# Two attentions of a fused kernel: scores from fp32 rows in row tiles instead of stacked bf16 parts

## The chip, the cores and the metric

The kernel runs on the 8 cores of one Trainium2 chip, the same program on every core. Its time is the device time of the slowest core in microseconds (us). A measurement of this kernel can tell a difference of some 0.2% from none.

## The reference

A chain of eight layers over 8 batches of 512 tokens with 128 features; the change lies in two of them. Both are softmax attentions with 16 heads of 8 features, one without and one with a causal mask:

```
q = (x @ wq + bq) * 8 ** -0.5     # 16 heads of 8 features
k = x @ wk + bk
v = x @ wv + bv
s = q @ k.T  (+ causal mask in layer 3)
p = exp(s - max(s)) / sum(exp(s - max(s)))
out = (p @ v) @ wo + bo + residual
```

Layer 1 (a1 in the code) sees all 512 keys and is followed by a norm and a mixture of experts; layer 3 (a3) is causal and is followed by a norm and a feed-forward layer.

## The kernel before

From layer 1 on each core owns one batch: 512 tokens as four tiles of 128 (TPG), features on partitions in `XT` [128, 512]. `attention` is called twice, with causal False and True.

**Heads and groups.** The 16 heads (AH) are four groups (HG) of four (JH). Work runs in stages: in stage s `S.first(s)` is the group whose row maxima are found, `S.second(s)` = s - LAG the group that is scored, exponentiated and summed. LAG is 2, so there are 7 stages: 0 and 1 with maxima alone, 2 and 3 with both, 4 and 5 with scores alone, 6 with what is left.

**Precision by stacking.** Scores want more than bf16. `attention` projects q and k with fp32 weights (L1371, L1372), splits each in three bf16 parts on VectorE and ScalarE (L1484 to L1488, L1520 to L1532), and SyncE's `stack` (L1336) copies the parts by DMA, 6 transfers for q and 6 for k, to 48 partition rows of `Qs` and `Ks` [128, 16 heads, 512] in bf16. Then one bf16 matmul over 128 rows is a score of nearly fp32 precision. TensorE waits for all 12 before its first score (semaphore `stacked`). The rows between are zero-filled in the mixtures of experts before: by ScalarE (L868) and by `clear_stacks` on GpSimd (L1287).

**Maxima.** `maxima(a, b)` (L1394) gives 16 matmuls per stage, one per head and query tile, 128 queries by all keys (by the keys up to the tile's end in a3, and there a bf16 matmul with `mnQ` adds the mask, L1396). Each goes to the next bank of a ring of three (banks 4, 5, 7; `RB`), where VectorE takes the row maximum (L1556) and frees the bank. After the last of a stage GpSimd splits the 16 columns of maxima in three bf16 parts, TensorE transposes them (L1449), VectorE copies them out (L1561), and SyncE writes them to three rows of `Qs` (L1350): `Ks` holds -1 there, so a score comes out less its maximum. The score of a group waits for that transfer (`mrows`).

**Scores and values.** `scores(kt, pair)` (L1411, mask L1413 in a3) writes two heads, keys on partitions, to two of banks 0 to 3; ScalarE exponentiates the pair (L1502) to `Pb`; `values(kt, group)` (L1428) multiplies by V, with a column of ones for the sum, for four heads in four column tiles of bank 6 (`OB`). At the end of a group ScalarE copies the bank out (L1509), TensorE turns it back to tokens ("ot", L315), and VectorE divides (L1568, L1570). The last stage joins all and multiplies by wo.

**Order.** Every engine's order is written by hand: TensorE's in `stage(s)`, the ring's in `Stages.ring`. Engines run in order, so what stands behind a wait on one engine waits too. An fp32 matmul shows in the trace as two records (two LDWEIGHTS, two MATMUL), an fp32 transpose as one.

Of the kernel before, what the change touches and what calls it, by code (L numbers as in the profile page):

```python
# [6 lines left out]
ALU = mybir.AluOpType  # L7
ACT = mybir.ActivationFunctionType
# [68 lines left out]
def fused_macaron_kernel(nc, x_in, w_in, e_in, s_in, q_in, own_in, out):  # L77


    with ExitStack() as ctx:  # L80
# [15 lines left out]
        env = dict(NT=NT, PS=PS, e_in=e_in, s_in=s_in, nc=nc, X=X, XN=XN, XT=XT, MV=MV, W=W, w=w, banks=banks)  # L96
# [20 lines left out]
        mixture_of_experts(own, "m0", clear="all")  # L117
# [3 lines left out]
        mixture_of_experts(own, "m1", clear="maxima")  # L121
# [643 lines left out]
def mixture_of_experts(env, name, clear=None):  # L765
# [4 lines left out]
    with ExitStack() as ctx:  # L770
# [31 lines left out]
        zeroed, cleared = sem("zeroed"), sem("cleared")  # L802
        own, added, measured = sem("own"), sem("added"), sem("measured")
        block = ctx.enter_context(nc.Block())
        gate_bank, up_bank, select_bank = (lambda n: banks[n % 2]), (lambda n: banks[2 + n % 2]), (lambda n: banks[4 + n % 2])
# [45 lines left out]
        def _(act):  # L851
# [13 lines left out]
            if clear == "all":  # L865
                for stack in (env["Qs"], env["Ks"]):
                    rest = stack[64:P].bitcast(F32).rearrange("p h n -> p (h n)")
                    act.activation(rest, w("zeros")[64:P].to_broadcast([P - 64, AH * N // 2]), ACT.Copy)  # L868
# [355 lines left out]
Q_REPEATS = [(0, 3), (1, 2), (2, 1)]  # L1224
ROWS = HD * sum(n for _, n in Q_REPEATS)
QROWS = ROWS + 3
HG = 4
JH = AH // HG
TWO_MINUS_ONES = float(np.uint32(0xBF80BF80).view(np.float32))


class Stages:


    LAG = 2
# [30 lines left out]
def attention_tiles(env, ctx):  # L1266
# [3 lines left out]
    return dict(Qs=sb("Qs", [P, AH, N], BF16), Ks=sb("Ks", [P, AH, N], BF16), Va=sb("Va", [P, TPG, AH * 32]))  # L1270


def clear_stacks(pool, env, first, cleared):

    Qs, Ks, Va = env["Qs"], env["Ks"], env["Va"]
    flat = lambda t: t.bitcast(F32).rearrange("p h n -> p (h n)")
    values = Va[:, :, :].rearrange("p t c -> p (t c)")
    jobs = [(flat(Qs[32:64]), 0.0)]  # L1280
    if first:
        jobs += [(flat(Ks[32:64]), TWO_MINUS_ONES), (values, 0.0),
                 (values.rearrange("p (k c) -> p k c", c=32)[:, :, HD:HD + 1], 1.0)]
    for n, (rows, value) in enumerate(jobs):
        if n:
            pool.wait_ge(cleared, n)
        pool.memset(rows, value).then_inc(cleared, 1)  # L1287


def attention(env, name, causal):  # L1290

    nc, X, XN, XT, MV, PS, w, banks, Qs, Ks, Va = (env[k] for k in ("nc", "X", "XN", "XT", "MV", "PS", "w", "banks", "Qs", "Ks", "Va"))
    S = Stages
    sfx = name[-1]
    with ExitStack() as ctx:
        sb, sem = phase(nc, ctx, name)
        Pb = sb("Pb", [P, 2, JH, N])
        qf, kf, qrest, krest = (sb(n, [P, N]) for n in ("qf", "kf", "qrest", "krest"))
        qparts, kparts = (sb(n, [P, 3, N], BF16) for n in ("qparts", "kparts"))
# [9 lines left out]
        q_step, k_step = sem("q_step"), sem("k_step")  # L1309
        v_ready = sem("v_ready")  # L1310
        stacked = sem("stacked")
        full = sem("full")
        free = sem("free")
        split = sem("split")
        mrows = [sem(f"mrow{h}") for h in range(HG)]
# [14 lines left out]
        beside = [(pq, pk) for pq, n in Q_REPEATS for pk in range(n)]  # L1330

        def stack(eng, parts, of, part, landed, side):

            for at_row in range(len(beside)):
                if beside[at_row][side] == part:
                    eng.dma_start(of[HD * at_row:HD * (at_row + 1), :, :], parts[:, part, :]).then_inc(landed, 16)  # L1336

        @block.sync
        def _(sp):
            for part in range(3):  # L1340

                sp.wait_ge(q_step, (2, 4, 5)[part])
                stack(sp, qparts, Qs, part, stacked, 0)
                sp.wait_ge(k_step, (2, 4, 5)[part])
                stack(sp, kparts, Ks, part, stacked, 1)
            for s in range(1, HG + 1):

                sp.wait_ge(free, RING[(s, "mt", 0)] + RB + 1)
                hg = s - 1
                sp.dma_start(Qs[ROWS:QROWS, hg * JH:hg * JH + JH, :], mT[:, hg % 2, :]).then_inc(mrows[hg], 16)  # L1350

        @block.gpsimd
        def _(pool):
            for s in range(HG):

                p = s % 2
# [1118 lines left out]
```

## Time and profile before

| | us |
|---|---|
| median of 3 runs | 888.02 (887.59 to 889.18) |
| the profiled execution, span of the slowest core | 888.4 |
| spans of the 8 cores | 881.7 to 888.4 |
| TensorE busy | 641.7 (72%) |
| VectorE busy | 545.0 (61%) |
| ScalarE busy | 371.8 (42%) |
| GpSimd busy | 222.4 (25%) |

The profiled execution's own time is its span, 0.4 us over the median. a1 runs from 508 to 615 us, a3 from 778 to 868 us. Busy time is the union of an engine's instructions; a TensorE record lasts until its results are out, so that back-to-back records overlap, and what a matmul costs in a row of others is read from the distance of starts. A fall of the granted clock to 0.5 is TensorE at 1.2 GHz, 1.00 is 2.4 GHz.

### The profile page before, as it was taken

How to read it: one execution, taken by the hardware profiler on the slowest of the kernel's cores; microseconds unless marked ns; L12 is line 12 of the kernel's file. 1: busy time of each engine (PE TensorE's matmuls, PEld its weight loads, DVE VectorE, ACT ScalarE, POOL GpSimd, SP SyncE). 2: the span in 40 equal slices, each digit the busy share in tenths (PEclk: the TensorE clock that was granted, in tenths of full speed). 3: DMA queues.
4: the chain of work that ended last, by engine and by line, in shares of the span. 5: the costliest groups of instructions: out<-in, count | busy, mean ns of one | idle time of the engine just before them, and what ended most of it. 6: DMA issues, size and time to landing. Idle time of an engine off the chain costs nothing. (4 is left out here: it accounts for less than half of the span.)

```text
span 888.4 us, 10729 instructions; the slowest of 8 cores (881.7 to 888.4 us)
## 1 busy us (share of the span) xinstructions
PE 641.7 (72%) x3625; PEld 387.1 (44%) x3625; DVE 545.0 (61%) x1432; ACT 371.8 (42%) x596; POOL 222.4 (25%) x280
## 2 busy tenths in 40 slices
PE   0999768999999969979965524994864516524984
PEld 0885554444444537758832411221442304311543
DVE  5567945777777774537859525943768487324722
ACT  1453446666666633335543500474522422200561
POOL 1100413344443424437417000000433104000000
PEclk9999669999999979999978756897777556756996
DMA  9000000000000000002000042000000000042000
GB/s 285 14 1 0 1 25 1 1 1 1 1 2 1 1 1 1 1 14 82 1 0 1 0 49 22 2 2 1 0 1 0 0 0 1 0 48 24 2 2 12
DMA packets 5311, 13.45 MB, mean 15 GB/s; under 512 B 552, under 2 KB 3848, under 8 KB 4872
## 3 DMA queue, kind: packets, MB, share of 16 engines
q1 hardware_dynamic: 4824, 9.77, 5.7%
q10 hardware_dynamic: 432, 2.99, 1.0%
q8 instruction: 29, 0.48, 0.2%
q14 instruction: 26, 0.21, 0.1%
HBM read 9.25 MB, written 0.26 MB: 11 GB/s over the span
## 5 line engine op out<-in xcount | busy, mean ns | idle before, releaser
L1556 DVE TENSOR_REDUCE a_mx<-PS 128x1 f32<-128x512 f32 (+3 forms) x128 | 67.0, 580 | 58.6 <-PE PS L1396 30.3
L1502 ACT ACTIVATE a_Pb<-PS 128x1024 f32<-128x1024 f32 (+3 forms) x64 | 53.4, 866 | 108.8 <-PE PS L1411 56.3
L1394 PE MATMUL PS<-Ks,Qs 128*128 128x512 bf16 (+3 forms) x128 | 45.9, 398 | 60.3 <-issue 55.0
L1817 PE MATMUL PS<-XT,W 128*128 128x512 f32 (+1 forms) x112 | 61.8, 664 | 0.0
L471 ACT ACTIVATE r_gates<-PS,W 128x256 f32<-128x256 f32 x96 | 41.1, 476 | 46.0 <-PE PS L428 42.8
L1394 PEld LDWEIGHTS PS<-Ks,Qs 128*128 128x128 bf16 x128 | 12.6, 103 | 94.4 <-issue 56.2
L2150 DVE TENSOR_TENSOR XN<-XN,PS 128x1024 f32<-128x1024 f32 x32 | 38.8, 1211 | 20.5 <-ACT ms_xt L1962 17.9
L422 PE MATMUL PS<-XT,W 128*128 128x256 f32 x192 | 49.3, 395 | 1.2 <-DMA own_slot<-own 1.2
L1361 POOL CAST a_ms<-a_mx 128x16 bf16<-128x16 f32 x8 | 1.6, 197 | 185.4 <-DVE a_mx L1556 185.4
L428 PE MATMUL PS<-r_c,W 128*128 128x256 f32 x192 | 47.7, 385 | 0.0
L1969 ACT ACTIVATE XN<-PS 128x1024 f32<-128x1024 f32 x32 | 33.0, 1031 | 23.5 <-PE PS L1849 23.4
L422 PEld LDWEIGHTS PS<-XT,W 128*128 128x128 f32 x192 | 37.9, 199 | 7.2 <-DMA own_slot<-own 1.6
L428 PEld LDWEIGHTS PS<-r_c,W 128*128 128x128 f32 x192 | 36.4, 195 | 4.7
L308 PE MATMUL PS<-W,own_XN 128*128 128x128 f32 x28 | 7.8, 435 | 39.6 <-DVE own_XN L265 34.0
L539 DVE TENSOR_TENSOR r_tmp<-r_gates,r_c 128x256 f32<-128x256 f32 x32 | 18.7, 585 | 28.7 <-ACT r_gates L471 28.3
L2021 POOL TENSOR_TENSOR ms_xw<-ms_xt,mb_ws 128x256 f32<-128x256 f32 x32 | 19.7, 616 | 65.1 <-ACT ms_xt L1962 65.1
L2135 DVE SCALAR_TENSOR_TENSOR ms_acc<-PS,W,ms_acc 48x511 f32<-48x511 f32 (+5 forms) x48 | 35.3, 735 | 1.0
L337 DVE SCALAR_TENSOR_TENSOR X<-PS,X 128x512 f32<-128x512 f32 x16 | 11.0, 689 | 40.6 <-PE PS L322 37.1
L1411 PE MATMUL PS<-Qs,Ks 128*128 128x512 bf16 (+3 forms) x128 | 34.6, 345 | 1.7 <-ACT a_Pb L1502 1.7
L2324 POOL TENSOR_TENSOR mo_gy<-mo_gt,mo_nT 128x512 f32<-128x512 f32 x16 | 20.3, 1270 | 37.5 <-ACT mo_gt L2306 37.5
L1428 PE MATMUL PS<-a_Pb,Va 128*32 128x512 f32 (+3 forms) x256 | 29.0, 525 | 0.8 <-ACT a_Pb L1502 0.7
L2359 PE MATMUL PS<-mo_nT,W 128*128 128x512 f32 x64 | 29.4, 603 | 0.1
(398 smaller groups left out, 1633.8 us busy)
## 6 DMA issues: line engine op xcount, KB each, us to landing
W<-w ACTq DMA_DIRECT2D x1, 1900.0 KB, 16.2
W<-w SPq DMA_DIRECT2D x1, 1900.0 KB, 19.7
WE<-e SPq DMA_DIRECT2D x1, 1536.0 KB, 11.1
Qs<-a_qparts SPq DMA_DIRECT2D x12, 128.0 KB
Ks<-a_kparts SPq DMA_DIRECT2D x12, 128.0 KB
X<-x ACTq DMA_DIRECT2D x2, 512.0 KB, 7.6
X<-x SPq DMA_DIRECT2D x2, 512.0 KB, 7.2
r_w_raw<-q SPq DMA_DIRECT2D x1, 560.0 KB, 7.6
```

Source lines behind the costliest of these rows:

```text
L422: pe.matmul(banks[3 * h_ + k][:, 0:HALF], w(wx), rows, start=True, stop=False)
L428: pe.matmul(banks[3 * h_ + k][:, 0:HALF], w(u), c[:, h_, :], start=False, stop=True).then_inc(sums_ready, 1)
L471: act.activation(gates[:, h_, k, :], banks[3 * h_ + k][:, 0:HALF], fn, bias=w(b)).then_inc(gate_ready, 1)
L1394: mm = pe.matmul(bank[:, 0:cols], Qs[:, h, qt * P:(qt + 1) * P], Ks[:, h, 0:cols], start=True, stop=not causal)
L1411: mm = pe.matmul(bank[:, q0:N], Ks[:, h, kt * P:(kt + 1) * P], Qs[:, h, q0:N], start=True, stop=not causal)
L1502: act.activation(Pb[:, kt % 2, 2 * pair:2 * pair + 2, q0:N], PS[:, 2 * pair:2 * pair + 2, q0:N], ACT.Exp).then_inc(exped, 1)
L1556: take(s, kind, n, lambda bank: dve.tensor_reduce(mx[:, s % 2, qt * JH + j:qt * JH + j + 1], bank[:, 0:cols], AX_X, ALU.max))
L1817: pe.matmul(banks[6 + (7 * v + k) % 2][0:rows, :], env["W"][:, a:a + rows], XT[:, bass.ds(b * N, N)], start=True, stop=True).then_inc(p1_f ...
L1969: act.activation(Eb[:, ci % 2, :, :].rearrange("p (q h) t -> p q (h t)", q=2), PS[:, 0:2, :], ACT.Exp).then_inc(decay, 1)
L2135: dve.scalar_tensor_tensor(acc[0:rows, i, j:N], bank[0:rows, 0:N - j], w("convw", rows)[:, i * DCONV + 3 - j:i * DCONV + 4 - j], acc[0:row ...
L2150: dve.tensor_tensor(Eb[:, p, :, :], Eb[:, p, :, :], bcs, ALU.mult).then_inc(mixed, 1)
L2359: mm = pe.matmul(banks[2 + m], env["W"][:, a:a + P], nT[:, u, k, :], start=(k == 0), stop=(k == 1))
```

## The change

It replaces bf16 stacking by fp32 rows that are used where the projection leaves them.

- **Spread weights.** `spread_heads` on ScalarE, at the end of the first mixture, copies wq and wk of both layers to `WP`, so that each head's 8 columns stand at the start of a slot of 32, zeros behind. A projection with a group's 128 columns (`project`) then puts the group's four heads at partitions 0, 32, 64 and 96, 8 rows each. There are four such projections for q and four for k (2 fp32 matmuls of 512 columns before, 8 now); the first of each and v stand ahead of stage 0, the other six inside it. Biases come by 16 small DMAs to `BP` (`load_head_biases`), issued in the first mixture. VectorE adds the bias to the first group of q, ScalarE to all others.
- **Scores.** Maxima and scores are fp32 matmuls over 8 and 9 rows, head j in row tile 32 j of the array (tile size 32 x 128). In a3 the mask remains a bf16 matmul over all 128 rows.
- **Maxima as a ninth row.** `mx` is [128, 2, 4, 128] with a head's maximum in column 32 j + 8 and zeros elsewhere. TensorE transposes it in fp32, VectorE adds the whole bank to `Qg`, whose ninth rows are zero; the ninth row of `Kg` is -1 by its bias. GpSimd's splits and SyncE's transfers go.
- **Order.** LAG is 1: 6 stages, 0 with maxima alone, 1 to 3 with both, 4 with scores alone. Maxima run through the four heads of a query tile (they ran through the query tiles of a head). In a3 a pair of scores comes first and its two masks after.
- GpSimd clears `mx` and adds the biases of the output, which VectorE did.

```
-                        h, qt = first * JH + n // 4, n % 4
+                        qt, j = n // JH, n % JH
+                        rows = slice(32 * j, 32 * j + HD)
...
-                            mm = pe.matmul(bank[:, 0:cols], Qs[:, h, qt * P:(qt + 1) * P], Ks[:, h, 0:cols], start=True, stop=not causal)
+                            mm = pe.matmul(bank[:, 0:cols], Qg[rows, first, qt * P:(qt + 1) * P], Kg[rows, first, 0:cols], start=True, stop=not causal)
                             if causal:
                                 mm = pe.matmul(bank[:, qt * P:cols], idb[:, :], mnQ[:, :], start=False, stop=True)
...
-                    for j in range(2):
-                        h = second * JH + 2 * pair + j
-                        bank = banks[2 * pair + j]
-                        mm = pe.matmul(bank[:, q0:N], Ks[:, h, kt * P:(kt + 1) * P], Qs[:, h, q0:N], start=True, stop=not causal)
-                        if causal:
-                            mm = pe.matmul(bank[:, q0:q0 + P], idb[:, :], mnT[:, :], start=False, stop=True)
+                    for half in range(2):
+                        j = 2 * pair + half
+                        rows = slice(32 * j, 32 * j + HD + 1)
+                        mm = pe.matmul(banks[j][:, q0:N], Kg[rows, second, kt * P:(kt + 1) * P], Qg[rows, second, q0:N], start=True, stop=not causal)
+                    if causal:
+                        for half in range(2):
+                            mm = pe.matmul(banks[2 * pair + half][:, q0:q0 + P], idb[:, :], mnT[:, :], start=False, stop=True)
...
-                if s == 0:
-                    pe.wait_ge(stacked, 16 * 2 * len(beside))
-                if second is not None:
-                    pe.wait_ge(mrows[second], 16)
...
+                if first is not None:
+                    pe.wait_ge(q_ready, first + 1)
+                    pe.wait_ge(k_ready, first + 1)
...
+            def project(kind, g):
+                if kind == "v":
+                    to_tokens(pe, OB, XT, w("wv" + sfx), True, True).then_inc(projected, 1)
+                    return
+                if g >= 2:
+                    pe.wait_ge(q_ready if kind == "q" else k_ready, g - 1)
+                x = QX if kind == "q" else KX
+                pe.matmul(home(kind, g), WP[:, x, g * P:(g + 1) * P], XT[:, :], start=True, stop=True).then_inc(projected, 1)
...
+            act.activation(Qg[:, g, :], home("q", g), ACT.Identity, bias=bq[:, g:g + 1], scale=HD ** -0.5).then_inc(q_ready, 1)
+            act.activation(Kg[:, g, :], home("k", g), ACT.Identity, bias=BP[:, KX, g:g + 1]).then_inc(k_ready, 1)
...
-                        take(s, kind, n, lambda bank: dve.tensor_copy(mT[:, (s - 1) % 2, :], bank.bitcast(BF16)[0:3 * JH, 0:N]))
+                        take(s, kind, n, lambda bank: dve.tensor_tensor(Qg[:, s - 1, :], bank, Qg[:, s - 1, :], ALU.add))
```

TensorE in a3, the start of stage 0. Before, one head's four query tiles, each with its mask (L1394 score, L1396 mask):

```order
L1394 MATMUL PS<-Ks,Qs 128x128
L1396 MATMUL PS<-a_mnQ,a_idb 128x128
L1394 MATMUL PS<-Ks,Qs 128x256
L1396 MATMUL PS<-a_mnQ,a_idb 128x128
L1394 MATMUL PS<-Ks,Qs 128x384
L1396 MATMUL PS<-a_mnQ,a_idb 128x128
L1394 MATMUL PS<-Ks,Qs 128x512
```

and now, where L1388 is the score over 8 rows, L1390 its mask over 128 rows and L1367 a projection of the next group:

```order
L1388 MATMUL PS<-Kg,Qg 128x128
L1390 MATMUL PS<-a_mnQ,a_idb 128x128
L1388 MATMUL PS<-Kg,Qg 128x128
L1390 MATMUL PS<-a_mnQ,a_idb 128x128
L1388 MATMUL PS<-Kg,Qg 128x128
L1390 MATMUL PS<-a_mnQ,a_idb 128x128
L1388 MATMUL PS<-Kg,Qg 128x128
L1390 MATMUL PS<-a_mnQ,a_idb 128x128
L1367 MATMUL PS<-own_XT,WP 128x512 x2
L1388 MATMUL PS<-Kg,Qg 128x256
```

The alternation of score and mask stays, in another order of heads, and two projections stand between the query tiles.

TensorE in a1, from the middle of the second quarter of a stage with both kinds of work to the end of the third. Before (L1411 scores, L1428 values, L1394 maxima, L315 outputs back to tokens):

```order
L315 MATMUL PS<-W,a_Os 128x128 x4
L1394 MATMUL PS<-Ks,Qs 128x512 x2
L1411 MATMUL PS<-Qs,Ks 128x512 x2
L1428 MATMUL PS<-a_Pb,Va 32x512 x4
L1394 MATMUL PS<-Ks,Qs 128x512 x2
L1411 MATMUL PS<-Qs,Ks 128x512 x2
L1394 MATMUL PS<-Ks,Qs 128x512 x2
```

and now (L1405 scores, L1423 values, L1388 maxima):

```order
L315 MATMUL PS<-W,a_Os 128x128 x4
L1405 MATMUL PS<-Qg,Kg 128x512 x2
L1388 MATMUL PS<-Kg,Qg 128x512 x2
L1405 MATMUL PS<-Qg,Kg 128x512 x2
L1423 MATMUL PS<-a_Pb,Va 32x512 x4
L1388 MATMUL PS<-Kg,Qg 128x512 x2
L1405 MATMUL PS<-Qg,Kg 128x512 x2
L1388 MATMUL PS<-Kg,Qg 128x512 x2
```

One pair of scores moved behind the outputs; the rest stands in the same order.

## Rows read from the trace of the kernel before

**Rows 1.** The page's head and its row of TensorE (busy us, share, instructions).

```profile
span 888.4 us, 10729 instructions; the slowest of 8 cores (881.7 to 888.4 us)
...
PE 641.7 (72%) x3625; PEld 387.1 (44%) x3625; DVE 545.0 (61%) x1432; ACT 371.8 (42%) x596; POOL 222.4 (25%) x280
```

**Rows 2.** Windows, a1: length, busy by engine, TensorE clock, DMA share, GB/s.

```profile
508.42:543.20 34.78, 6.51 (x16) 3.84 (x16) 6.58 (x13) 2.55 (x4) 0.00 (x0) 0.55 0.43 45
543.20:553.47 10.27, 7.84 (x18) 1.74 (x18) 9.61 (x17) 0.00 (x0) 0.00 (x0) 0.83 0.00 0
553.47:563.47 10.00, 9.83 (x22) 2.44 (x23) 9.93 (x18) 0.22 (x1) 0.84 (x5) 0.50 0.01 3
...
575.58:588.38 12.80, 12.62 (x79) 3.76 (x71) 10.79 (x19) 8.46 (x10) 0.83 (x5) 1.00 0.01 2
...
598.00:607.40 9.40, 7.99 (x50) 2.06 (x50) 0.55 (x2) 7.20 (x8) 0.00 (x0) 1.00 0.00 0
```

**Rows 3.** The same windows view, a3: before stage 0, stages 0 and 3, the end.

```profile
777.80:810.32 32.52, 4.84 (x12) 2.61 (x13) 5.98 (x12) 1.95 (x3) 0.00 (x0) 0.55 0.45 49
810.32:818.29 7.97, 6.80 (x37) 3.29 (x37) 7.15 (x17) 0.00 (x0) 0.00 (x0) 0.64 0.01 2
...
836.00:845.80 9.80, 9.66 (x96) 4.97 (x94) 7.11 (x17) 5.22 (x9) 0.06 (x2) 1.00 0.01 3
...
855.00:861.00 6.00, 5.26 (x58) 2.47 (x59) 0.55 (x2) 4.45 (x9) 0.00 (x0) 1.00 0.01 3
```

**Rows 4.** Timeline, a1's head: start, us, engine, line, op, tiles, count [idle before <-releaser].

```profile
514.02 1.85 PE L322 MATMUL PS<-W,own_XT 128*128 128x128 f32 x8
...
514.27 0.69 ACT L1484 ACTIVATE a_kf<-PS,W 128x512 f32<-128x512 f32 x1 [4.10 <-PE PS L1372]
...
521.72 2.02 SPq L1336 DMA_DIRECT2D Ks<-a_kparts  x1
...
543.23 1.98 PE L1394 MATMUL PS<-Ks,Qs 128*128 128x512 bf16 x4 [27.36 <-issue]
```

**Rows 5.** Timeline, a3's head on TensorE.

```profile
781.42 1.30 PE L322 MATMUL PS<-W,own_XT 128*128 128x128 f32 x8
...
810.35 0.27 PE L1394 MATMUL PS<-Ks,Qs 128*128 128x128 bf16 x1 [27.63 <-issue]
```

**Rows 6.** Timeline, TensorE in layer 0: a matmul over 16 rows, then a column tile.

```profile
152.97 0.69 PE L1862 MATMUL PS<-ms_H,ms_CT 16*128 16x256 f32 x2
...
153.59 0.39 PE L1863 MATMUL PS<-ms_xw,ms_xt 128*16 128x256 f32 x1
```

**Rows 7.** Timeline, TensorE in a mixture: full-array fp32 matmuls back to back.

```profile
465.79 1.02 PE L820 MATMUL PS<-own_XT,WE 128*128 128x512 f32 x2
466.65 1.02 PE L823 MATMUL PS<-own_XT,WE 128*128 128x512 f32 x2
```

**Rows 8.** Timeline, TensorE in a1: two scores, four heads' values, maxima.

```profile
569.35 0.59 PE L1411 MATMUL PS<-Qs,Ks 128*128 128x512 bf16 x2
569.88 1.06 PE L1428 MATMUL PS<-a_Pb,Va 128*32 128x512 f32 x8
570.88 0.61 PE L1394 MATMUL PS<-Ks,Qs 128*128 128x512 bf16 x2
```

**Rows 9.** Timeline, a1: reductions on VectorE, one exponential, four transposes.

```profile
571.30 2.48 DVE L1556 TENSOR_REDUCE a_mx<-PS 128x1 f32<-128x512 f32 x4 [0.44 <-PE PS L1394]
...
576.84 1.03 ACT L1502 ACTIVATE a_Pb<-PS 128x1024 f32<-128x1024 f32 x1 [0.88 <-PE PS L1411]
...
592.26 0.60 PE L315 MATMUL PS<-W,a_Os 128*128 128x128 f32 x4
```

**Rows 10.** Instructions on the tile Qs: the fill on ScalarE (ns, min/median/max).

```profile
L868 ACT ACTIVATE Qs<-W x1: 3614/3614/3614, 492.9 to 492.9; 64x4096 f32<-64x4096 f32 x1
```

More of the change, by code:

```diff
@@ L116, in fused_macaron_kernel @@
         norm_and_transpose(own, "n3", then=ACT.Sigmoid)
-        mixture_of_experts(own, "m0", clear="all")
+        mixture_of_experts(own, "m0", heads=True)
         norm_and_transpose(own, "n4", pe=True, then=ACT.Exp)
@@ L120, in fused_macaron_kernel @@
         norm_and_transpose(own, "n5", then=ACT.Sigmoid)
[L121 removed]
+        mixture_of_experts(own, "m1")
         norm_and_transpose(own, "n6", transposed=False, then=ACT.Silu)
@@ L864, in _ @@
             prefetch_table(act, env, ACT.Sqrt)
[L865 to L868, printed above, removed]
+            if heads:
+                spread_heads(act, env, w, cleared)
         @block.gpsimd
@@ L1269, in attention_tiles @@
     sb = lambda name, shape, dt=F32: ctx.enter_context(nc.sbuf_tensor(name, shape, dt))
[L1270 to L1287, printed above, removed]
+    return dict(Qg=sb("Qg", [P, HG, N]), Kg=sb("Kg", [P, HG, N]), Va=sb("Va", [P, TPG, AH * 32]),
+                WP=sb("WP", [P, len(SETS), AH * 32]), BP=sb("BP", [P, len(SETS), HG]),
+                biases_landed=ctx.enter_context(nc.semaphore("biases_landed")))
@@ L1327, in attention @@
         target = X if causal else XN
[L1330 to L1350, printed above, removed]
+        PROJECTIONS = [("q", 0), ("k", 0), ("v", 0), ("q", 1), ("k", 1), ("q", 2), ("k", 2), ("q", 3), ("k", 3)]
@@ L1430, in values @@
                     mm.then_inc(pv_done, 1)
[L1432 to L1443 removed]
+                if first is not None:
+                    pe.wait_ge(q_ready, first + 1)
+                    pe.wait_ge(k_ready, first + 1)
+                if s == 0 and causal:
+                    pe.wait_ge(masks, 3)
+                maxima(0, 2)
                 if S.first(s - 1) is not None:
[L1445 removed]
+                    pe.wait_ge(free, RING[(s - 1, "s1", 15)] + RB + 1)
+                    pe.wait_ge(mx_cleared, 1)
                     def make(bank):
                         for t in range(TPG):
[L1449 removed]
+                            mm = pe.transpose(bank[:, t * P:(t + 1) * P], mx[:, (s - 1) % 2, t, :], w("ident"))
                         return mm
                     give(s, "mt", 0, make)
[L1452 removed]
+                maxima(2, 4)
+                if s == 0:
+                    for kind, g in PROJECTIONS[3:5]:
+                        project(kind, g)
+                values(3, before)
+                if second is not None:
+                    pe.wait_ge(free, RING[(s, "mt", 0)] + RB + 1)
+                scores(0, 0)
+                maxima(4, 5)
+                scores(0, 1)
+                maxima(5, 6)
+                scores(1, 0)
+                maxima(6, 8)
+                if s == 0:
+                    for kind, g in PROJECTIONS[5:7]:
+                        project(kind, g)
                 scores(1, 1)
                 values(0, second)
[L1455 to L1456 removed]
                 if before is not None:
```

170 lines of the change are left out of this document (83 added, 87 removed).

## The prediction

> **What bounds the kernel now.** Of the page I read the head first: the profiled execution's span is 888.4 us against a median of 888.0 us, so the sum is made on the span and nothing lies around it; TensorE is busiest, 72% of the span [rows 1]. That share is a mean over some twenty phases, and the change touches the two attentions, so I went to the busy time by window. The first attention (a1, no mask) starts at 508.4 us: 35 us in which TensorE works 6.5 us [rows 2]. In the timeline the last projection starts at 514.0 and takes 1.85; TensorE is idle for 27.36 us until the first score, and the last stacking transfer was issued at 521.7: it waits for transfers [rows 4]. The third-layer attention (a3, causal) does the same, 27.63 us idle until 810.35 [rows 3, 5]. Behind that stand the stages. With maxima alone they take 10.0 to 10.3 us in a1, with everything 12.8; in a3 8.0 and 9.8. TensorE shows 12.6 of 12.8 us busy there, but a bf16 score occupies the array for only 0.21 us (two start at 569.35, the next work at 569.88), while VectorE needs 2.48 us for four reductions, 0.62 each: in a1 VectorE and ScalarE (1.03 us per exponential) set the pace, and TensorE has slack that its busy time hides [rows 2, 8, 9].
>
> **What goes.** The first score needs q, k and v projected and the q and k rows of one head group biased. In a1 v is done at 514.02 + 1.85 = 515.9; k's bias on ScalarE is done at 515.0 and q's on VectorE before it [rows 4]. So scores start at 515.9, not 543.2: **27.3 us earlier**. In a3 v is done at 781.42 + 1.30 = 782.7, allow 782.9: **27.4 us earlier** [rows 5]. Splitting q and k in three bf16 parts goes with it; it lay inside this stretch and is not counted twice. GpSimd's splits of the maxima, the 12-row transfers and their waits go too. The lag between maxima and scores falls from two stages to one, so each attention has one stage less.
>
> **What comes, piece by piece at 2.4 GHz.** A full-array fp32 matmul of 512 columns is two records 0.43 us apart, 0.86 us in all (465.79, then 466.65 after two records) [rows 7]. The nearest thing to a score in a row tile is the 16-row fp32 matmul of 256 columns: it starts at 152.97 and the next work, of another tile shape, at 153.59, so it holds the array 0.62 us: 0.43 streaming and 0.19 for the first weights and for emptying the array before the shape changes [rows 6]. Hence a row-tile slot is 0.19 + 0.86 = **1.05 us** for 512 columns, 0.84 for 384, 0.62 for 256, 0.41 for 128. The old slot was 0.21. A change from a bf16 full-array matmul to another shape costs 0.53 - 2 x 0.21 = 0.10; so a causal mask of 128 columns between row tiles holds 0.05 + 0.10 = 0.15 [rows 8].
>
> Whether two heads in different row tiles overlap no row shows. The nearest are the values in four column tiles: eight fp32 records in 1.00 us where one after the other would take 4 x 0.86 = 3.4 [rows 7, 8]. Bounds: a pair costs 1.05 us (full overlap) or 1.91 (none). I take full overlap, since rows and columns are both disjoint parts of one array; none is a rival.
>
> **a3, the place that decides.** In the new order each maximum's row-tile matmul is followed by its full-array mask, and then by the next head's. The mask needs the whole array, so no two heads can overlap: sixteen maxima of a stage are serial. Four widths: 1.20 + 0.99 + 0.77 + 0.56 = 3.5, times four heads **14.1 us**. Scores come as pairs and two masks: 1.25 + 1.04 + 0.82 + 0.61 = 3.7, times two **7.4 us**. Values 1.00 + 0.79 + 0.57 + 0.36 = 2.7. The maxima's four fp32 transposes and those of the outputs 0.55 each, as the 0.60 of four shows [rows 9]. A full stage is 25.3, with 1 us of waits 26.3 (was 9.8). VectorE's and ScalarE's work per stage (7.1 and 5.2 us) hides under it [rows 3]. Stage 0 has 14.1 and six fp32 projections (6 x 0.86 + 3 x 0.1 = 5.4), and some 3 us because the array starts at 1.2 GHz as it did before (granted clock 0.64): 22.5. Stage 1 has no outputs: 25. Stages 2 and 3: 52.6. Stage 4 and the last values: 7.4 + 2.7 + 0.6 + 2.7 of waits = 13.4. Sum 113.5; 782.9 + 113.5 = 896.4 against 861.0: **+35.4 us**. Bounds of the same sum: no waits and no cold start, +28; pairs without overlap (4.3 us more in each of four stages), +52.
>
> **a1.** There is no mask, so row tiles may overlap, but the maxima pass through a ring of three banks. A quarter of a stage: maxima 10 and 11 in 0.96 us (0.11 of weights, 0.86); maximum 12 follows, but 13 needs the bank of 10, which is free after 0.96 + 0.16 (a record runs on that long past its streaming: 1.02 for two started 0.43 apart [rows 7]) + 0.05 (allowed for the semaphores) + 0.62 (its reduction) = 1.8; the score pair stands behind 13 in TensorE's queue and ends at 1.8 + 0.96 = 2.8; emptying and values 1.1: 3.85 us. Four quarters 15.4, both transposes 1.1, and 2 us at the start for the last reduction of the stage before: 18.5 (was 12.8); stage 1 without outputs 17. Stage 0: sixteen reductions 10.4, six projections 5.1 with three refills of 1.1 less what VectorE still reduces meanwhile (1.8), cold start 1.5: 18.5. The last stages: 9.4 before, and 0.53 longer score pairs in four turns of the loop with ScalarE, half a microsecond spare: 12. Sum 18.5 + 17 + 37 + 12 = 84.5; 515.9 + 84.5 = 600.4 against 607.4: **-7 us**. Bounds: quarters of 3.1 us, if waits and work fall together better, give -16; quarters of 4.5 give +1.
>
> **Edits at nothing.** The bias adds go from VectorE to GpSimd, beside stage 0, wanted only by the last addition. The bias columns' sixteen transfers are issued in the mixture some 40 us before use. Zero filling: ScalarE's 3.6 us per fill before [rows 10] ran behind its last exponentials; it fills less now and copies 128 columns four times. If that cover were gone it would be up to 7 us, in either direction; I keep it at 0.
>
> **Sum:** 888.4 - 7 + 35.4 = 916.8, **917 us**. The saving at both heads is 54.7 us; it is more than given back in the stages, mostly by a3's serial maxima.
>
> **Rivals.**
> 1. *Faster: the masks do not hold the row tiles apart.* If the array let the next heads' row tiles run beside or before the mask, a3's stages would be a1's scaled by width (320 of 512 columns) plus masks, some 14 us; 12 + 13 + 28 + 9 = 62, a3 ends 16 us earlier and the kernel at 888.4 - 7 - 16 = 865. It decides from the point where a maximum's mean slot falls from 0.88 by 28.4 / 64 = 0.44 us. Against it: each change of shape in the trace waits for the array to empty [rows 6, 8]. 8%.
> 2. *Records in strict order.* Then a head's second record waits for its first, and the next head's for that: three passes for a pair, not two. Pairs cost 0.43 us more at 512 columns: in a3 1.07 x 2 x 4 = 8.5, in a1 eleven pair slots x 0.43 x 3 and 5 in the first and last stages = 19: 944 us. The eight value records speak against it, as three passes and more would not fit in 1.00 us, but they are column tiles [rows 8]. 11%. The Trainium skill (TensorE: Matmul & The Clock Gate, The mechanism, under packing small matmuls) has matmuls start and end strictly in program order; by that rule this is the case that comes out. It also measured a 3.07-fold gain for four row tiles, which would put the sum between the forecast and this rival.
> 3. *No overlap of row tiles.* a1: 32 x 0.86 + 4.0 + 1.1 + 1 = 33.5 per full stage, 19.5 + 32 + 67 + 20 = 138.5 in all, +47; a3 +52: 988 us. 6%.
> 4. *The clock stays at 1.2 GHz.* In a1's second stage it was 0.50 with TensorE 98% busy [rows 2]; every slot above doubles: some +85 in a3 and +55 in a1, 1057 us. For 2.4 GHz: all later stages of both had 1.00 [rows 2, 3], and these wait less. 4%.
> That the change does not do what it says (8-row matmuls treated as full ones) is case 3 by its price: the 16-row rows above are narrow already.
>
> **How the numbers follow.** Forecast 71%, rivals 8, 11, 6 and 4. The forecast's own range is 890 to 940, from the bounds -16/+1 and +28/+45; below 890 it has 2%. The range of 890 to 965 takes in rival 2 and leaves out 1, 3 and 4 and the lower tail. A measurement of this kernel tells 0.2% (1.8 us) from no change. Faster 8%, same 2%, slower 90%.
>
> **What would show it.** First score about 516 in a1 and 783 in a3, with no idle time of 27 us. In a3's timeline of TensorE score and mask alternate, with starts some 1.05 and 0.15 us apart at 512 columns, at clock 1.00, and VectorE waits for TensorE; a full stage of 26 us. In a1 the two score records of a pair start within 0.02 us of each other; 0.4 apart would be rival 2, 0.86 rival 3. Wrong would be: starts of several heads before a mask, a stage of a3 under 20 us, a stage of a1 over 22.

## The result, and the profile after

The changed kernel takes **1030.4 us** (median of 4 runs, 1029.6 to 1035.1) against 888.2 us for the kernel before: a ratio of **1.160, 95% interval 1.158 to 1.163**, slower by 142 us. The prediction said 917 us, 890 to 965. The sign was right; the size was not, and the time lies outside the range. In some executions of any of these kernels one die shows a lower granted clock and the time is some per cent longer; medians and ratios of totals here and below leave those executions out.

The page after, its head, its row of TensorE and its clock (tenths of full speed by slice of 25.7 us), and the rows of the new scores:

```profile
span 1027.8 us, 11227 instructions; the slowest of 8 cores (1015.1 to 1027.8 us)
...
PE 844.5 (82%) x3884; PEld 457.2 (44%) x3905; DVE 537.7 (52%) x1420; ACT 376.8 (37%) x609; POOL 208.3 (20%) x248
...
PEclk9998599999998998988765666587556855555556
...
L1564 DVE TENSOR_REDUCE a_mx<-PS 128x1 f32<-128x512 f32 (+3 forms) x128 | 73.2, 589 | 173.2 <-PE PS L1390 118.4
L1388 PE MATMUL PS<-Kg,Qg 8*128 8x512 f32 (+3 forms) x256 | 146.4, 858 | 4.7 <-DVE a_mx L1564 4.7
```

TensorE is 203 us busier than in [rows 1], VectorE waits 173 us for maxima, most of it for the causal mask of L1390, and the digits of the clock are 5 and 6 where the attentions stand (a1 in slices 21 to 25, a3 in slices 33 to 39).

Windows of a1: stages 0 to 3, then the last stage with the last values. Columns as in [rows 2].

```profile
509.00:535.00 26.00, 22.83 (x50) 6.76 (x49) 11.69 (x18) 4.12 (x6) 0.00 (x0) 0.70 0.00 1
535.00:563.50 28.50, 27.73 (x93) 9.69 (x92) 11.19 (x17) 8.19 (x8) 0.00 (x0) 0.50 0.00 0
563.50:592.00 28.50, 27.74 (x105) 8.79 (x104) 11.65 (x19) 8.56 (x9) 0.00 (x0) 0.62 0.00 1
592.00:619.00 27.00, 25.62 (x104) 8.79 (x104) 11.05 (x18) 8.56 (x9) 0.00 (x0) 0.63 0.00 1
619.00:640.00 21.00, 19.09 (x80) 4.41 (x79) 1.24 (x3) 8.91 (x11) 0.00 (x0) 0.61 0.00 1
```

The same for a3, which answers to [rows 3]:

```profile
812.50:846.00 33.50, 33.50 (x72) 12.86 (x70) 8.81 (x18) 4.55 (x7) 0.00 (x0) 0.60 0.00 1
846.00:890.00 44.00, 44.00 (x125) 15.90 (x124) 8.55 (x17) 5.63 (x8) 0.00 (x0) 0.50 0.00 0
890.00:935.00 45.00, 45.00 (x136) 16.41 (x135) 8.81 (x18) 6.12 (x9) 0.00 (x0) 0.50 0.00 0
935.00:978.00 43.00, 42.22 (x134) 15.64 (x135) 9.10 (x19) 6.12 (x9) 0.00 (x0) 0.54 0.00 0
```

A full stage takes 27 to 28.5 us in a1 and 43 to 45 in a3. TensorE is busy nearly throughout, and from stage 1 on the granted clock is 0.50 to 0.63: it works at 1.2 GHz for all or most of the time, where the stages of the kernel before had 1.00 from the third on [rows 2, 3].

The two heads, on TensorE and around it. This is the timeline of a1's head, which answers to [rows 4]:

```profile
503.57 3.75 PE L1367 MATMUL PS<-own_XT,WP 128*128 128x512 f32 x4 [0.94 <-PEq L249]
...
507.12 1.91 PE L322 MATMUL PS<-W,own_XT 128*128 128x128 f32 x8
...
507.43 0.69 ACT L1509 ACTIVATE Kg<-PS,BP 128x512 f32<-128x512 f32 x1 [4.16 <-PE PS L1367]
508.96 1.26 PE L1388 MATMUL PS<-Kg,Qg 8*128 8x512 f32 x6
```

The first maximum starts 5.4 us behind the first projection, where it stood 32.75 us behind it before. There is no idle stretch left.

On the slowest core of either trace, by the starts of the same pieces of work, in us:

| stretch | before | after | change | forecast |
|---|---|---|---|---|
| start to a1's first projection | 510.5 | 503.6 | -6.9 | 0 |
| a1, first projection to first maximum | 32.75 | 5.39 | -27.4 | -27.3 |
| a1, first maximum to last copy of outputs | 64.2 | 130.4 | +66.2 | +20.3 |
| on to a3's first projection | 170.5 | 169.1 | -1.4 | 0 |
| a3, first projection to first maximum | 32.5 | 5.07 | -27.4 | -27.4 |
| a3, first maximum to last copy of outputs | 49.8 | 185.7 | +135.9 | +63 |
| end | 28.2 | 28.7 | +0.4 | 0 |

The changes add up to 1027.8 - 888.4 = 139.4 us. Two rows hold the whole miss: the stages. Between cores with the same code the stages differ by up to 9 us: on four cores a3's took 177 us, and on one of them a1's took 139.

### The profile page after: what moved, and what is told of

The parts are those of the page before. It is cut to its first block and busy times, and to the rows that moved or that the text cites. A ratio compares the mean times of both kernels' runs of the same rounds, so it can differ in the third digit from the quotient of the medians.

```text
span 1027.8 us, 11227 instructions; the slowest of 8 cores (1015.1 to 1027.8 us)
## 1 busy us (share of the span) xinstructions
PE 844.5 (82%) x3884; PEld 457.2 (44%) x3905; DVE 537.7 (52%) x1420; ACT 376.8 (37%) x609; POOL 208.3 (20%) x248
## 5 line engine op out<-in xcount | busy, mean ns | idle before, releaser
L1564 DVE TENSOR_REDUCE a_mx<-PS 128x1 f32<-128x512 f32 (+3 forms) x128 | 73.2, 589 | 173.2 <-PE PS L1390 118.4
L1388 PE MATMUL PS<-Kg,Qg 8*128 8x512 f32 (+3 forms) x256 | 146.4, 858 | 4.7 <-DVE a_mx L1564 4.7
L1405 PE MATMUL PS<-Qg,Kg 9*128 9x512 f32 (+3 forms) x256 | 88.3, 880 | 1.4 <-ACT a_Pb L1523 1.2
L1388 PEld LDWEIGHTS PS<-Kg,Qg 8*128 8x128 f32 x256 | 48.0, 277 | 53.4 <-issue 26.6
L1423 PE MATMUL PS<-a_Pb,Va 128*32 128x512 f32 (+3 forms) x256 | 47.8, 842 | 0.0
L1405 PEld LDWEIGHTS PS<-Qg,Kg 9*128 9x128 f32 x256 | 29.5, 291 | 25.5 <-ACT a_Pb L1523 11.7
L539 DVE TENSOR_TENSOR r_tmp<-r_gates,r_c 128x256 f32<-128x256 f32 x32 | 18.5, 579 | 28.4 <-ACT r_gates L471 27.9
L2028 POOL TENSOR_TENSOR ms_xw<-ms_xt,mb_ws 128x256 f32<-128x256 f32 x32 | 19.7, 615 | 65.1 <-ACT ms_xt L1969 65.1
L409 PE MATMUL PS<-W,XN 128*128 128x128 f32 x64 | 11.1, 311 | 25.4 <-DVE XN L385 25.4
L1575 DVE RECIPROCAL a_rs<-PS 128x16 f32<-128x16 f32 x8 | 2.1, 258 | 57.1 <-PE PS L315 57.1
```

The source lines that it names most:

```text
L1388: mm = pe.matmul(bank[:, 0:cols], Qg[rows, first, qt * P:(qt + 1) * P], Kg[rows, first, 0:cols], start=True, stop=not causal)
L1405: mm = pe.matmul(banks[j][:, q0:N], Kg[rows, second, kt * P:(kt + 1) * P], Qg[rows, second, q0:N], start=True, stop=not causal)
L1423: mm = pe.matmul(OB[32 * j:32 * j + 32, q0:N], Va[:, kt, 32 * h:32 * h + 32], Pb[:, kt % 2, j, q0:N], start=(kt == 0), stop=(kt == TPG - 1))
L1564: take(s, kind, n, lambda bank: dve.tensor_reduce(mx[:, s % 2, qt, column:column + 1], bank[:, 0:cols], AX_X, ALU.max))
```

## Experiments

Eight kernels ran, in two sessions on two other chips. There the kernel before took 905.7 us (one run) and 908.4 us (median of 5), and the changed kernel did not run. So I compare the lengths of stages, and not totals, unless both are from one session. On the first of these chips (full_rows, rows32, bf16_rows, no_mask) the first projection of a1 on the slowest core starts at 515 to 527 us, not at 504: 11 to 24 us of those totals arise ahead of the change, and the totals expected below did not allow for them. "Stage" is the distance between the starts of two successive additions of maxima on VectorE. In the kernel before these are 9.9 to 10.6, 12.2, 11.8 us in a1 and 7.1, 10.2, 10.4 in a3; after, 29.2, 27.9, 26.5 and 44.0, 45.6, 42.1.

**Theory A: TensorE's clock stays at 1.2 GHz because only a few of the array's rows work.** Rivals: B, the changes of shape between row tiles, masks and column tiles keep it low; C, fp32 in the row tiles does; D, long runs of masks and shapes whatever the rows.

### full_rows: the same scores over all 128 rows

```diff
-                        rows = slice(32 * j, 32 * j + HD)
+                        rows = slice(0, P)
...
-                        rows = slice(32 * j, 32 * j + HD + 1)
+                        rows = slice(0, P)
```

> The changed kernel, but every maximum and score contracts over all 128 rows of Qg and Kg instead of a head's 8 or 9, and the k bias fills 0.25 instead of 1 so that numbers stay finite; the heads are thereby mixed, so the attention's result is not the reference's. Order, waits, record count and columns stay. Theory A (the clock stays at 1.2 GHz because so few of the array's rows work in a row tile): the granted clock in the stages rises to 1.00, heads no longer overlap: a1's full stage 27.4 + 4.4 + 1.1 + 1 = 34 us, a3's 9.4 + 9.4 + 2.9 + 1.1 + 2 = 25 us (44 now), the kernel near 955 us. Theory B (the clock stays low because TensorE waits for banks and changes shapes so often): waits are the same or more, the clock stays at 0.50, a1's stage doubles to 66 us, the kernel is over 1100 us.

Measured 976.1 us (expected near 955), 1.078 times the kernel before in its session, where the changed kernel was 1.160 times it: with sixteen times the rows in every score and no overlap at all, a3 from first maximum to last copy takes 105.7 us **instead of 185.7**. Windows of a3, stages 1 to 3, in full_rows:

```profile
859.00:883.00 24.00, 23.62 (x123) 12.96 (x123) 7.90 (x17) 5.64 (x8) 0.00 (x0) 1.00 0.00 1
883.00:908.00 25.00, 24.79 (x141) 13.98 (x140) 8.87 (x20) 6.13 (x9) 0.00 (x0) 1.00 0.00 1
908.00:933.00 25.00, 24.16 (x137) 12.93 (x135) 8.57 (x18) 6.13 (x9) 0.00 (x0) 1.00 0.00 1
```

The clock is 1.00, and a stage of a3 is 24.3 to 24.8 us on all eight cores, where it was 42 to 46 at 0.50. The order of the work, the masks and the fp32 passes are the same, so B and C fall as sole causes. In a1 the stages take 36, 33.1 and 32.2 us at a clock of 0.87 to 1.00: slower than 28, since there the row tiles' overlap is lost. That is the price the prediction had for a1 without overlap (33.5).

### rows32: each row tile with its full 32 rows

```diff
-                        rows = slice(32 * j, 32 * j + HD)
+                        rows = slice(32 * j, 32 * j + 32)
...
-                        rows = slice(32 * j, 32 * j + HD + 1)
+                        rows = slice(32 * j, 32 * j + 32)
```

> The changed kernel with maxima and scores over all 32 rows of a head's row tile instead of 8 and 9; the added rows of Qg are zero, so nothing is computed differently. Theory A1 (rows in use count): 4 times the rows, the clock rises in part of the stages, 950 to 1010 us. Theory A2 (the tile or its data counts, not the rows named by the instruction): within 0.5% of 1028 us, clock 0.50 as now. Theory B expects no change either.

Measured 1018.6 us, above the 950 to 1010 of theory A1. The cores differ: spans of 978 to 1017 us, of which up to 26 us stand ahead of a1 (its first projection starts at 501 to 527 us), so the total decides nothing and the windows do. Windows of core 2: a1's stages 1, 2 and 3, and a3's stage 2.

```profile
528.30:546.20 17.90, 17.01 (x93) 6.26 (x94) 10.95 (x18) 7.97 (x8) 0.00 (x0) 0.93 0.00 0
546.20:565.20 19.00, 17.90 (x105) 6.11 (x106) 11.47 (x21) 8.35 (x9) 0.00 (x0) 1.00 0.00 1
565.20:583.70 18.50, 16.80 (x104) 5.76 (x108) 10.23 (x19) 8.35 (x9) 0.00 (x0) 1.00 0.00 1
...
847.40:893.00 45.60, 45.60 (x137) 16.79 (x137) 9.10 (x19) 6.12 (x9) 0.00 (x0) 0.50 0.00 0
```

In a1, where several heads run side by side and now fill up to four times 32 rows, the clock rises to 1.00 on this core and a stage falls from 28 to 18.5 us; over all cores a1's stages together take 92 to 106 us instead of 130. In a3, where the masks leave one head at a time (32 of 128 rows), the clock stays at 0.50 to 0.54 and a full stage at 42 to 46 us. One edit, with two outcomes according to how many rows are at work together: the strongest support for A. The added rows of `Qg` hold zeros, and the clock rises all the same: the rows that the instruction names count here and not what they hold, so theory A2 falls. The forecast's stage of a1, 18.5 us at 2.4 GHz, is met when the clock is there.

### bf16_rows: Qg and Kg in bf16

```diff
-    return dict(Qg=sb("Qg", [P, HG, N]), Kg=sb("Kg", [P, HG, N]), Va=...
+    return dict(Qg=sb("Qg", [P, HG, N], BF16), Kg=sb("Kg", [P, HG, N], BF16), Va=...
```

> The changed kernel with Qg and Kg in bf16: the same row tiles, order and waits, one pass of the array instead of four per score; precision is bf16's. Theory A (rows): the clock stays at 0.5 to 0.6 in the stages; a maximum's slot in a3 falls to about 0.6 us, its full stage from 44 to about 23 us, a1's from 28.5 to about 16, the kernel near 915 us. Theory C (fp32 passes hold the clock down): clock 1.00, a3's full stage 13, a1's 13, the kernel near 865 us.

Measured 900.2 us (expected near 915). Windows of a1, stages 1 to 3, in bf16_rows, on the slowest core:

```profile
544.00:559.00 15.00, 12.87 (x59) 2.33 (x58) 10.02 (x17) 7.76 (x8) 0.00 (x0) 0.50 0.00 0
559.00:577.00 18.00, 15.75 (x73) 3.18 (x72) 10.91 (x20) 8.25 (x9) 0.00 (x0) 0.50 0.00 1
577.00:596.00 19.00, 16.23 (x77) 3.63 (x79) 10.70 (x19) 8.25 (x9) 0.00 (x0) 0.50 0.00 0
```

One record for a score where fp32 has two, and a quarter of the streaming (0.21 us against 0.86 for 512 columns at 2.4 GHz by the prediction's slots). The clock is still 0.50 in a1's first two full stages on all cores but one (0.55), 0.50 to 0.72 in its third, and 0.50 to 0.69 in a3's stages, 20.1 us each on most cores. C falls: fp32 isn't needed for the low clock. TensorE also works less here, so this run alone could not tell few rows from little work.

### no_mask: the changed kernel without causal masks

```diff
                             mm = pe.matmul(bank[:, 0:cols], Qg[rows, first, qt * P:(qt + 1) * P], ...
-                            if causal:
-                                mm = pe.matmul(bank[:, qt * P:cols], idb[:, :], mnQ[:, :], start=False, stop=True)
...
-                    if causal:
-                        for half in range(2):
-                            mm = pe.matmul(banks[2 * pair + half][:, q0:q0 + P], idb[:, :], mnT[:, :], start=False, stop=True)
```

> The changed kernel without the causal mask's matmuls in layer 3: what lies above the diagonal inside a tile is not masked, so the result is not the reference's. It prices what the prediction called the place that decides: masks that keep the heads' row tiles from overlapping. Prediction's reading: heads overlap then, a3's full stage falls from 44 us to a1's 28.5 scaled by width and some waits, 19 to 22 us, the kernel to 935 to 955 us, at 0.5 clock. If it was the clock alone and masks cost only their own slots: 0.25 us x 24 per stage, 6 us, the kernel near 1005 us. Theory B (changes of shape hold the clock down): the clock rises to 1.00 in a3 and the kernel goes under 910 us.

Measured 981.9 us. Windows of a3, stages 1 to 3, in no_mask, on the slowest core:

```profile
869.00:891.00 22.00, 20.82 (x92) 7.74 (x92) 7.42 (x18) 5.52 (x8) 0.00 (x0) 0.50 0.00 1
891.00:915.00 24.00, 22.89 (x108) 9.01 (x106) 8.46 (x20) 6.01 (x9) 0.00 (x0) 0.50 0.00 1
915.00:938.50 23.50, 21.80 (x104) 8.12 (x106) 7.59 (x18) 6.01 (x9) 0.00 (x0) 0.50 0.00 0
```

The clock hardly moves (0.50, on six cores 0.58 in one of the stages), so the changes from mask to row tile do not hold it down: B falls. The stage does move, from 44 to 22.4 and from 45.6 to 23.9 us at the same clock, a little above the 19 to 22 expected. The total missed its 935 to 955 us: a1 starts 20 us later on this chip, and its stages, whose code is that of the changed kernel, took 139 to 144 us at a clock of 0.50 where they had 130 at 0.50 to 0.63. So masks cost 22 us of a full stage of a3, most of it not their own columns (6 us by the estimate in the expectation) but the overlap that they forbid. Of a3's +135.9 us the serial order is thus a cause of its own, next to the clock, and the prediction had named it.

### short_rows: the kernel before, its scores over 8 rows

```diff
-  pe.matmul(bank[:, 0:cols], Qs[:, h, qt * P:(qt + 1) * P], Ks[:, h, 0:cols], ...
+  pe.matmul(bank[:, 0:cols], Qs[32:32 + HD, h, qt * P:(qt + 1) * P], Ks[32:32 + HD, h, 0:cols], ...
...
-  pe.matmul(bank[:, q0:N], Ks[:, h, kt * P:(kt + 1) * P], Qs[:, h, q0:N], ...
+  pe.matmul(bank[:, q0:N], Ks[32:32 + HD, h, kt * P:(kt + 1) * P], Qs[32:32 + HD, h, q0:N], ...
```

> The kernel before with maxima and scores over 8 rows (rows 32 to 39 of the stacks, one of the six products of parts) in place of 128; it leaves the other five products and the maximum's rows out of the scores. Same records, same columns, same masks, same transfers. Theory A (the clock of a stretch follows how much of the array works): the stages of a1 and a3 from the second on, which had a granted clock of 0.92 to 1.00, fall to 0.5 to 0.7; each score takes twice as long, TensorE has slack in a1, so a1's stages grow little and a3's from 50 us to 60 to 75; 895 to 915 us. Theory D (long runs of shape changes and masks, or fp32 passes, hold the clock down, not rows): clock and time of the stages as before, 886 to 890 us.

Measured 975.2 us (one run) against 908.4 in its session. The profiled execution is another one, of 994.4 us; its clock and stages below are alike on all eight cores. This is the test from the other side: the old kernel, records, columns, masks and transfers as they were, and nothing but the rows changed. Windows of its a1 and a3, two in each in which maxima and scores stand together:

```profile
580.00:606.00 26.00, 26.00 (x79) 6.12 (x76) 14.03 (x23) 10.40 (x11) 1.67 (x8) 0.50 0.00 0
606.00:629.00 23.00, 23.00 (x76) 5.36 (x74) 9.48 (x17) 9.21 (x11) 0.83 (x4) 0.50 0.00 1
...
882.00:912.00 30.00, 30.00 (x117) 9.13 (x116) 10.44 (x22) 7.64 (x11) 1.67 (x8) 0.50 0.00 1
912.00:936.00 24.00, 24.00 (x101) 7.76 (x100) 7.69 (x17) 5.84 (x10) 0.83 (x4) 0.50 0.00 1
```

The granted clock is 0.50 in both attentions up to the end of a3, where three cores have 0.65. Where maxima and scores stand together, [rows 2, 3] have 1.00 and late_fill and groups, of the same session, 0.80 to 1.00. a1's stages together go from 64 to 97 us and a3's from 50 to between 97 and 100, on all eight cores: at least 80 us, more than the 67 us between the totals. Theory A had the direction and the clock but not the size: it expected a1 to grow little, 60 to 75 us in a3 and 895 to 915 us in all. It took only the scores to be slower and TensorE to have slack in a1; here TensorE is busy for 26.00 of 26.00 us, so everything between the scores, values and transposes included, counts at the low clock too. D falls: masks and shapes are those of the kernel before.

### late_fill: the kernel before, GpSimd's zero-fill after VectorE's routing

The stretch ahead of a1 became 6.9 us shorter in the changed kernel. What changed there is on VectorE. GpSimd and VectorE of the kernel before, at 480 us:

```profile
480.95 3.50 POOL L1287 MEMSET Qs<- 32x4096 f32 x1
484.51 3.50 POOL L1287 MEMSET Ks<- 32x4096 f32 x1
488.07 2.08 POOL L1287 MEMSET Va<- 128x2048 f32 x2
```

```profile
480.97 3.53 DVE L955 CAST m_cws<-m_cw 128x64 bf16<-128x64 f32 x1
484.54 0.22 DVE L956 TENSOR_TENSOR m_cw<-m_cw,m_cws 128x64 f32<-128x64 f32 x1
484.80 3.27 DVE L957 CAST m_cws<-m_cw 128x64 bf16<-128x64 f32 x1
488.10 0.23 DVE L958 TENSOR_TENSOR m_cw<-m_cw,m_cws 128x64 f32<-128x64 f32 x1
488.36 1.57 DVE L959 CAST m_cws<-m_cw 128x64 bf16<-128x64 f32 x1
```

Each cast ends within 0.1 us of the end of a memset: 484.50 and 484.45, 488.07 and 488.01. After the change, where no such memset runs on GpSimd, the first cast is

```profile
L957 DVE CAST m_cws<-m_cw x2: 195/195/195, 481.4 to 680.4; 128x64 bf16<-128x64 f32 x2
```

The third is as short ahead of both attentions; the second takes 1.19 us ahead of a3, beside a tensor_tensor of GpSimd of 1.26 us.

The experiment moves the memsets only:

```diff
                 pool.wait_ge(prod, ITEMS)
+                pool.wait_ge(r, ROUTE_STEPS)
                 clear_stacks(pool, env, clear == "all", cleared)
```

> The kernel before with one line more: GpSimd's zero-fill of the stacks waits until VectorE is through with its steps of the routing, casts of the weights included. Theory: the memsets of 3.5 us held up VectorE's bf16 casts of 128x64 (3.53, 3.27, 1.57 us where others take 0.20), and the mixture ahead of a1 lost 7.8 us, that ahead of a3 3.3 us, to that. It expects casts of 0.20 us everywhere and 877 to 881 us, 0.8 to 1.3 % less than 888. Rival: the casts were slow for another reason (their reads, a DMA), or the memsets now slow whatever VectorE does next (the products of the experts): then the time stays within 0.3 % of 888.

The casts answer to the first theory. In late_fill:

```profile
L956 DVE CAST m_cws<-m_cw x2: 195/195/195, 488.6 to 651.3; 128x64 bf16<-128x64 f32 x2
L957 DVE TENSOR_TENSOR m_cw<-m_cw,m_cws x2: 224/711/1198, 488.8 to 651.5; 128x64 f32<-128x64 f32 x2
L958 DVE CAST m_cws<-m_cw x2: 195/196/196, 490.1 to 651.8; 128x64 bf16<-128x64 f32 x2
...
L960 DVE CAST m_cws<-m_cw x2: 195/195/195, 490.6 to 652.3; 128x64 bf16<-128x64 f32 x2
```

From the first cast to the end of the last it takes 1.2 to 2.2 us on every core, where before it was 5.2 (four cores) or 8.95 us (the other four) ahead of a1 and 4.5 to 5.3 us ahead of a3. From the last copy of a1 to a3's first projection it is 166.5 to 168.8 us on the eight cores; in short_rows, whose code there is that of the kernel before and which ran in the same session, 171.2 to 173.0. The whole time is 896.4 us (2 runs, 894.2 and 898.7) against 908.4 (5 runs, 900.8 to 909.3), 1.3% less, where 0.8 to 1.3% was expected; with two runs and no interval this agrees with the theory and does not establish the size. In short_rows only three of the eight cores have the long casts ahead of a1, so what there is to win differs from execution to execution. The wait is shown and its removal is shown.

The Trainium skill (SBUF — State Buffer, Who interferes with whom) has VectorE in some forms, casts among them, and GpSimd take one pair of ports as an exclusive lock for a whole instruction. The trace agrees: 3.53 us beside a memset for a cast that takes 0.195 alone.

### groups: stacking transfers cut by head group

```diff
-            for part in range(3):
-                sp.wait_ge(q_step, (2, 4, 5)[part])
-                stack(sp, qparts, Qs, part, stacked, 0)
+            for g in range(HG):
+                for part in range(3):
+                    if g == 0:
+                        sp.wait_ge(q_step, (2, 4, 5)[part])
+                    stack(sp, qparts, Qs, part, stacked[g], 0, g)
...
-                if s == 0:
-                    pe.wait_ge(stacked, 16 * 2 * len(beside))
+                if first is not None:
+                    pe.wait_ge(stacked[first], 16 * 2 * len(beside))
```

> The kernel before, its stacking transfers cut by head group: group g holds heads g, g+4, g+8, g+12, each of the 12 transfers becomes four of a quarter of the bytes, and a stage waits for its own group's twelve alone. Theory: the 27.4 us idle ahead of the first maximum is mostly bytes and queue, of which a quarter is needed; first maximum of a1 at about 525 where it was 543, of a3 likewise 15 to 18 us earlier, sum 852 to 862 us. Rival: 48 issues of a fixed price each are the bound (27.4 / 12 = 2.3 us each, if the price is per transfer, makes the first group no earlier and the last 80 us later): 888 or more, up to 960, with TensorE waiting in every stage.

Measured **884.6 us** (3 runs, 882.9 to 885.2) against 908.4 in its session: ratio **0.975, 95% interval 0.970 to 0.981**, so faster than the kernel before, though the interval does not tell whether by 2% or more, and so faster than the changed one. The expected 852 to 862 us were 26 to 36 us below 888; measured are 24 us below 908. TensorE around a1's head in groups, on the slowest core:

```profile
523.33 2.05 PE L1373 MATMUL PS<-own_XT,W 128*128 128x512 f32 x2 [0.94 <-PEq L249]
...
536.38 3.77 PE L1396 MATMUL PS<-Ks,Qs 128*128 128x512 bf16 x7 [7.70 <-issue]
```

13.1 us from projection to first maximum, not 32.75: 19.7 us of the head are gone. The start was expected at about 525 us and is 536 here, with a projection that starts 13 us later. The stages give part of it back: a1's take 72 us instead of 64, a3's 62 instead of 50. The trace shows where, and it is not the wait for a group's own transfers (0.9 us, once, in a3). It is the first score in each attention:

```profile
548.97 0.39 DVE L1563 COPY a_mT<-PS 12x512 bf16<-12x512 bf16 x1
...
557.39 0.61 SPq L1336 DMA_DIRECT2D Ks<-a_kparts  x1
558.04 22.42 SPq L1352 DMA_DIRECT2D Qs<-a_mT  x3
...
560.35 1.01 PE L1413 MATMUL PS<-Qs,Ks 128*128 128x512 bf16 x2 [5.13 <-issue]
```

The maxima of the first group are copied out by 549.4, but SyncE writes them to `Qs` only at 558.0, behind the last of the 48 stacking transfers, one of which it issues per 0.65 us; TensorE sits idle for 5.1 us before its first score. In a3 the write is issued at 814.4, 11.6 us behind its copy, and TensorE sits idle for 9.9 us. So the rival's price per transfer is real, though about a quarter of its 2.3 us, and it is paid in SyncE's order. The clock is 1.00 again in the last stages.

### groups_late: both

The edits of late_fill and groups together.

> Both edits of the kernel before together: zero-fill after VectorE's routing steps, and stacking transfers by head group. If both theories hold they add, 841 to 853 us, faster than both kernels. If the zero-fill now ends behind the first stacking transfer, which writes into the cleared rows, the transfers wait for it and less than half of the 8 to 11 us is left.

Measured 884.2 us (2 runs, 881.6 and 886.9), ratio 0.975, interval 0.967 to 0.983: no better than groups, and not the expected sum (841 to 853 us). Ahead of a1 the casts of groups took 2.1 us on all cores already, since there they started after 486 us, behind the memsets; the second edit had only the mixture ahead of a3 left to mend (4.5 to 5.3 us of casts, then 1.2 to 2.2). There the traces show its gain: from a1's last copy to a3's first projection groups has 170.9 to 172.5 us on the eight cores and groups_late 167.4 to 168.2. The totals do not show it.

No run has causal maxima in pairs (two scores, then two masks), masks issued four times, or all heads in one row tile. So what pairs would win back in a3, and whether more full-array masks raise the clock, stays open.

## Why the prediction was wrong, by its own steps

- **The heads: right.** -27.3 and -27.4 us forecast, -27.4 and -27.4 measured. First maximum "about 516" came at 509.0, by the 6.9 us of the stretch ahead of it.
- **Row tiles overlap: right.** At 900.95 in a3 a pair of 384 columns has four records, and the next work starts 1.59 us later; a single maximum of 256 columns (902.86) holds the array for 1.15 us. If 256 columns stream for 0.86 us at 1.2 GHz and 0.29 is loading and emptying, 384 columns give 1.28 + 0.29 = 1.57 for a pair with full overlap, 2.21 for rival 2's three passes and 2.85 without overlap. Rivals 2 and 3 fall. The strict order of starts and ends by which rival 2 would come out is not what these two-record matmuls show.
- **Masks hold row tiles apart: right.** TensorE in a3, after:

```profile
900.74 0.29 PE L1390 MATMUL PS<-a_mnQ,a_idb 128*128 128x128 bf16 x1
900.95 1.65 PE L1405 MATMUL PS<-Qg,Kg 9*128 9x384 f32 x4
902.54 0.39 PE L1408 MATMUL PS<-a_mnT,a_idb 128*128 128x128 bf16 x2
902.86 1.22 PE L1388 MATMUL PS<-Kg,Qg 8*128 8x256 f32 x2
904.01 0.29 PE L1390 MATMUL PS<-a_mnQ,a_idb 128*128 128x128 bf16 x1
904.23 1.22 PE L1388 MATMUL PS<-Kg,Qg 8*128 8x256 f32 x2
```

  Score, mask, score, 1.37 us from one head to the next; no_mask shows what that order costs. Rival 1 falls.
- **The terms at 2.4 GHz: right where they can be seen.** A full stage of a1 was to take 18.5 us; rows32 has 18.5 and 19.0 at clock 1.00. A stage of a3 was to take 26.3; full_rows, as serial as the changed kernel though over all rows, has 24.3 to 24.8, so the forecast's term was some 1.5 us too large. Its a1 has 32 to 33 for the 33.5 of rival 3.
- **The clock: wrong, and this is the step that failed.** The prediction costed each piece "at 2.4 GHz" and gave rival 4, the clock that stays at 1.2 GHz, 4%, because "all later stages of both had 1.00, and these wait less". It took TensorE's waiting for what sets the clock. But what changed most was how much of the array a busy TensorE uses, 8 or 9 of 128 rows for each head. The clock stayed at 0.50 to 0.63, and a1's stages took 130.4 us for 84.5, a3's 185.7 for 113.5: 46 + 72 = **118 us**, the whole miss of 111 us (1027.8 - 917) and the 7 to 8 us by which the stretches ahead of the attentions came out shorter. It also tripped the prediction's own sign of being wrong, a stage of a1 over 22 us. Rival 4's 1057 us assumed +55 and +85. It was closest, and too high because not every part of a slot doubles (the 256-column slot and mask take 1.37 us, not 2 x 0.77 = 1.54) and because part of a1 did run at the high clock.
- **Edits at nothing: a size missed.** The zero-fill stood at 0 with "up to 7 us in either direction", and ScalarE's share of it was all that was looked at. GpSimd's share held up VectorE: 6.9 us less ahead of a1 in the measured stretch, 7.8 us by the three casts of the slowest core (8.37 against 0.59). The trace of before had the row: a cast of 128 x 64 at 3532 ns, eighteen times the 195 ns that the same cast takes elsewhere.

What in the old profile could have warned? [rows 2] has one window at 0.50 in a1 with TensorE 98% busy: maxima and little else, over all 128 rows. Busy TensorE at half clock was there to see; I read it as a start that passes. The Trainium skill (TensorE: Matmul & The Clock Gate, What's actually happening) ties the clock to how busy the engine has been. Here busy time as the profile shows it does not tell: 44.00 us busy of 44.00 at a clock of 0.50.

**Open.** The runs tell rows apart from order, shapes, passes and masks. They do not tell how many rows are enough, nor whether it is rows by themselves or the product of rows, columns and time: the window at 0.50 in [rows 2] has scores over 128 rows and TensorE 98% busy. Nor do they tell why the clock differs between executions of the same code: rows32's stages of a1 had 0.89 to 1.00 on one core and 0.64 to 1.00 on another.

## What to carry to other kernels

Before packing small products into row tiles, ask what TensorE's clock will do: a matmul over few rows takes as long as one over 128 (0.43 us of streaming for 256 fp32 columns over 16 rows, 0.86 for 512 over 128 [rows 6, 7]), and if it fills the engine's time, everything beside it may run at half speed too. A full-array operation between two row tiles cancels their overlap; grouping such operations is the thing to try, though no run here has it. When a wait for transfers is the target, cutting the transfers so that the first stage needs a quarter of them won 2.5% here, after the stages had given back 8 and 12 us of some 39 won at the two heads, because the write that the first score needs was issued behind all 48 transfers, while the version without transfers lost 16%.

## What the runs showed of the hardware

- The granted clock followed the rows at work: over 8 of 128 rows 0.50 in all stages of short_rows with TensorE 98 to 100% busy; over 128 rows, one head at a time, 1.00 in a3 of full_rows; over 32-row tiles 0.50 to 0.54 where heads are serial, up to 1.00 where they overlap. Rows are not all of it: [rows 2] has 0.50 for 10.00 us over 128 rows.
- A bf16 cast of 128 x 64 on VectorE takes 0.195 us, and 3.53 us while a memset of 32 x 4096 runs on GpSimd; fp32 tensor_tensor of the same shape between them kept its 0.22 us. Beside a tensor_tensor of GpSimd (1.27 us) that same tensor_tensor took 1.20 us in late_fill.
- 48 transfers of a quarter of the bytes were no slower for the first stage than 12 whole ones: the first twelve were through some 20 us sooner.
